# Four-expert ends, GpSimd subtractions and grouped value products in an eight-core transformer kernel

## What was changed

It has three parts. The last expert of ffn0 adds up in banks 0 and 1 instead of 5 and 0, so the wait for the scaling of expert 1 goes; the sums of the second half go to bank 4; and VectorE scales expert 1 one step earlier. GpSimd's subtractions of L1_w1 wait for all eight roundings before the first, and its next three wait for both halves of the low part of ffn0's input. In att0's groups 0 to 2 the value products of key tiles 0, 1 and 3 stand together after the group's last unit instead of after units 7, 10 and 11; the fourth stays in the next group, and group 3 keeps its places.

```diff
-BANKS0 = (4, 5, 6, 5)
+BANKS0 = (4, 5, 6)
 def last_bank(m, part):
-    return (m.bank[BANKS0[-1]], m.bank[0])[part]
+    return m.bank[part]
 def sums_bank(m, part):
-    return (m.bank[7], m.bank[1])[part]
+    return (m.bank[7], m.bank[4])[part]
...
     def second_layer(s):
-        if first and e == E - 1:
-
-            t.wait_ge(sig["scaled"], run * (E - 1) + 2)
...
         if s == 7:
             keep_row(1)
             scale_expert(0)
+            scale_expert(1)
         split_g(s)
     keep_row(2)
-    scale_expert(1)
     keep_row(3)
     scale_expert(2)
...
-AFTER_UNIT = {7: ("values", 0, 0), 10: ("values", 0, 1), 11: ("values", 0, 3)}
+AFTER_UNIT = {7: (0,), 10: (1,), 11: (3,)}
+AFTER_GROUP = (0, 1, 3)
 AFTER_NEXT = {2: ("values", 1, 2), 3: ("gather", 1), 6: ("average", 1)}
...
+            if g == GROUPS - 1:
+                items.extend(("values", g, j) for j in AFTER_UNIT.get(u, ()))
+            elif u == NU - 1:
+                items.extend(("values", g, j) for j in AFTER_GROUP)
...
             def second_low(s):
                 if s == -2:
+                    g.wait_ge(w1_high, 8)
                     for i in range(7):
                         low1(0, i)
                 if s == -1:
+                    g.wait_ge(sigs["ffn0"]["xl"], 2 * HALVES)
                     low1(0, 7)
                     low1(1, 0)
                     low1(1, 1)
```

More of the change, by code:

```diff
@@ L287, in second_layer @@
             t.wait_ge(w.split2, n // w.tiles_per_piece + 1)
-        if first and e == E - 1:
-            t.wait_ge(sig["scaled"], run * (E - 1) + 2)
         ring = s % RING
         rows = [slice((n + k) * P, (n + k + 1) * P) for k in range(PAIR)]
-        parts = [(Y[e], slice(0, S))]
-        if e == E - 1:
+        if e < E - 1:
+            parts = [(Y[e], slice(0, S))]
+        else:
             parts = [(last_bank(m, part), slice(part * HALF, (part + 1) * HALF)) for part in range(HALVES)]
@@ L785, in second @@
             items.append(("second", g, u))
[L786 to L789, removed]
+            if u in AFTER_NEXT and g > 0:
+                what, back, *tile_no = AFTER_NEXT[u]
+                items.append((what, g - back, *tile_no))
+            if g == GROUPS - 1:
+                items.extend(("values", g, j) for j in AFTER_UNIT.get(u, ()))
+            elif u == NU - 1:
+                items.extend(("values", g, j) for j in AFTER_GROUP)
         passed = max(passed, until)
```

## The computation

```python
# LN = layer norm. 4-expert FFN: top 2 of 4, hidden 512. 16-expert FFN: top 2 of 16, hidden 256.
x = x + 0.5 * L0_ffn(LN(x))          # stage ffn0, run 0
x = x + L0_attn(LN(x))               # stage att0: 16 heads of 8, causal
x = x + 0.5 * L0_ffn(LN(x))          # stage ffn0, run 1, same weights
x = x + 0.5 * L1_ffn(LN(x))          # ffn1, run 0
x = x + L1_attn(LN(x))               # att1: one head, rotary
x = x + 0.5 * L1_ffn(LN(x))          # ffn1, run 1

def L0_ffn(x):                       # all four experts are computed, the weights are 0 for two
    for e in range(4):
        h = gelu(xi @ We1[e] + be1[e]); yo = h @ We2[e] + be2[e]
        out = out + yo * combine_w[..., e:e + 1]
def L0_attn(x):
    logits = einsum('bhqd,bhkd->bhqk', q, k) * scale      # then causal mask, softmax
    return einsum('bhqk,bhkd->bhqd', attn, v) @ Wo.T
```

## The kernel as it stood

| what | before |
|---|---|
| time, median of 2 runs | 304.7 us (298.94 and 310.47) |
| profiled execution, its own time | 299.43 us |
| span of the slowest core (core 0) | 297.7 us; the others 293.8 to 296.8 |
| mean granted TensorE clock, core 0 | 0.970 |
| busy, share of the span | PE 90%, PEld 70%, DVE 70%, ACT 60%, POOL 23% |
| chain that ended last, by engine | PE 64%, DVE 19%, ACT 8%, issue 5%, DMA 2%, POOL 1% |

### Its profile

The page is one execution under the profiler, slowest core; times in us unless marked ns, Lnnn a source line. Parts: engine busy times, 40 slices in busy tenths (PEclk is TensorE's granted clock), DMA queues, the critical chain, the costliest instruction groups (busy, mean ns, idle before and its releaser), DMA issues.

```text
span 297.7 us, 4003 instructions; the slowest of 8 cores (293.8 to 297.7 us)
## 1 busy us (share of the span) xinstructions
PE 268.5 (90%) x1494; PEld 207.1 (70%) x1494; DVE 207.1 (70%) x389; ACT 179.7 (60%) x288; POOL 69.9 (23%) x81
## 2 busy tenths in 40 slices
PE   6898967989999967899788989999889999899995
PEld 6686765665666536687586767888676878688874
DVE  3379656798666587366737449989956774798894
ACT  1698911756657746688601797775522559778642
POOL 5035513066222495263331100000011120000000
PEclk9999979999999999599979799999999999999999
DMA  6999200000000000000000000000000000000001
GB/s 116 234 287 319 113 1 2 0 1 0 2 2 0 2 0 0 0 3 0 1 2 0 0 0 2 0 0 0 3 0 0 2 0 0 2 1 0 0 3 35
DMA packets 3540, 8.46 MB, mean 28 GB/s; under 512 B 576, under 2 KB 1856, under 8 KB 3264
## 3 DMA queue, kind: packets, MB, share of 16 engines
q1 hardware_dynamic: 3520, 8.20, 10.0%
HBM read 7.93 MB, written 0.26 MB: 28 GB/s over the span
## 4 chain that ended last, share of the span: by engine, by line
PE 64%; DVE 19%; ACT 8%; issue 5%; DMA 2%; POOL 1%; SPq 0%; ACTq 0%
PE psum L187 7%; PE psum L190 7%; PE psum L193 7%; DVE ffn_gl L704 4%; PE psum L902 4%; PE psum L937 3%; PE psum L459 3%; DVE high_L_w L1636 3%; PE psum L455 2%; PE psum L958 2%; PE psum L301 2%; PE psum L456 2%; PE psum L213 2%; DMA kept_L_w_raw<-in_L_w 2%; PE psum L302 2%
## 5 line engine op out<-in xcount | busy, mean ns | idle before, releaser
L510 ACT ACTIVATE ffn_g<-psum,small_s 128x512 f32<-128x512 f32 x64 | 42.6, 686 | 11.1 <-PE psum L193 10.8
L699 DVE TENSOR_TENSOR ffn_g<-ffn_g,psum 128x1024 f32<-128x1024 f32 x32 | 38.9, 1216 | 13.6 <-PE psum L213 13.4
L517 ACT ACTIVATE ffn_gh<-ffn_g 128x1024 fp32r<-128x1024 f32 x32 | 33.4, 1057 | 17.3 <-DVE ffn_g L699 17.2
L704 DVE TENSOR_TENSOR ffn_gl<-ffn_g,ffn_gh 128x1024 fp32r<-128x1024 f32 (+1 forms) x34 | 39.1, 1156 | 4.5 <-ACT ffn_gh L517 4.5
L190 PE MATMUL psum<-xTh,kept_L_w_low 128*128 128x512 f32 x96 | 39.4, 410 | 0.3 <-DVE kept_L_w_low L1566 0.3
L1105 DVE TENSOR_REDUCE neg_max<-psum 128x2 f32<-128x1024 f32 (+3 forms) x32 | 25.0, 820 | 9.2 <-PE psum L908 9.0
L1048 ACT ACTIVATE probs_pT<-psum 128x512 f32<-128x512 f32 (+1 forms) x48 | 23.2, 527 | 12.7 <-PE psum L937 10.5
L637 DVE TENSOR_TENSOR ffn_gl<-ffn_g,ffn_gh 128x1024 fp32r<-128x1024 f32 x16 | 19.6, 1227 | 14.7 <-ACT ffn_gh L382 14.6
L144 POOL TENSOR_TENSOR ln_rstd<-ln_ve,neg_half 128x2 f32<-128x2 f32 x12 | 8.7, 726 | 84.6 <-DVE ln_ve L100 84.4
L167 ACT ACTIVATE xTh<-psum 128x256 fp32r<-128x256 f32 x12 | 4.4, 382 | 37.6 <-PE psum L157 37.6
L187 PE MATMUL psum<-xTh,high_L_w 128*128 128x512 f32 x64 | 26.1, 408 | 0.9 <-ACT xTh L167 0.9
(11 more groups left out here) (215 smaller groups left out, 572.5 us busy)
## 6 DMA issues: line engine op xcount, KB each, us to landing
kept_L_w_raw<-in_L_w SPq DMA_DIRECT2D x2, 2048.0 KB, 17.4
kept_L_w_raw<-in_L_w SPq DMA_DIRECT2D x8, 256.0 KB, 7.0
cos_sin<-in_cos_sin SPq DMA_DIRECT2D x1, 512.0 KB, 18.8
kept_L_proj_raw<-in_L_proj SPq DMA_DIRECT2D x1, 320.0 KB, 20.3
X_s<-in_X SPq DMA_DIRECT2D x1, 256.0 KB, 3.0
kept_L_qkvo_raw<-in_L_qkvo SPq DMA_DIRECT2D x1, 256.0 KB, 10.6
out<-X_s SPq DMA_DIRECT2D x2, 128.0 KB, 1.8
kept_L_router_raw<-in_L_router SPq DMA_DIRECT2D x1, 128.0 KB, 6.0
```

The lines of the kernel that those rows point to most:

```text
L510: a.activation(m.g[e % G_RING][:, k, :], H[n % HBANKS], ACT.Gelu, bias=w.b1[:, n:n + 1]).then_inc(sig["g_done"], 1)
L517: a.activation(m.gh[e % RING][:, :, :], m.g[e % G_RING][:, :, :], ACT.Copy).then_inc(sig["gh"], 1)
L699: v.tensor_tensor(g, g, row.rearrange("p (o s) -> p o s", o=1).to_broadcast([P, PAIR, S]), ALU.mult).then_inc(sig["scaled"], 1)
L704: v.tensor_tensor(m.gl[e % G_RING][:, :, cols], m.g[e % G_RING][:, :, cols], f32(m.gh[e % RING][:, :, cols]), ALU.subtract).then_inc(sig[" ...
```

## Measured

New time over old: 0.9572, so faster.

| | before | after |
|---|---|---|
| time, median | 299.43 us (298.37 to 310.47, 10 runs) | 288.09 us (285.89 to 303.17, 11 runs) |
| ratio | 1 | 0.9572, 95% interval 0.9544 to 0.9601 |
| span of the slowest core, profiled | 297.7 us | 287.2 us |
| median span of the 8 cores | 295.05 us | 283.35 us |

1 - 0.9572 of 299.43 us is 12.8 us (11.9 to 13.7).

What follows compares the result with a forecast made beforehand. TensorE was taken to bound the kernel where the change acts, except in holes other engines make. 7.0 + 2.7 + 0.8 = 10.5 us off 299 us gave 288.5 us, range 284 to 296.

Steps and rivals of the forecast that it cites:

- The ends of ffn0: End of ffn0 runs 0 and 1: TensorE's 2.81 and 2.76 us waits for VectorE's scaling of expert 1 go; 7.0 us.
- VectorE's last rows as the new limit: Ends of ffn0: VectorE becomes the limit through the last two rows, so no more than 2 x 3.5 us.
- the 3.5 us per run: Each end of ffn0: gain from the closed hole, with 0.7 us put on slow matmuls behind it.
- GpSimd's subtractions kept out of the way of VectorE's roundings and of the norm: End of att0 and the norm behind it: GpSimd and VectorE kept apart stop hindering each other; net 2.7 us.
- the hole in att0: End of att0: roundings shrink well below 8.60 us and TensorE's 2.25 us wait at its last averages goes.
- 1.9 us forecast for the norm: Norm behind att0: two instructions take 2.50 us beside GpSimd, 0.60 us without it; 1.9 us goes.
- about 1.5 us back: Norm behind att0: seven later subtractions stand ahead of its power on GpSimd's queue, costing about 1.5 us.
- The value products put together: att0's value products: fewer tile shape changes save 1.0 us, a lump may starve other engines; counted as 0.8 us.
- 0.15 us for each of six changes between tile shapes: att0's value products: each avoided tile shape change saves perhaps 0.15 us, put at 1.0 us for six.
- the counterweight that the forecast named: att0's value products: a lump of products may starve the other engines by as much as the 1.0 us saved.
- The sum of 10.5 us: Whole kernel: 7.0 + 2.7 + 0.8 = 10.5 us off the undisturbed 299 us.
- The way to slower: ffn0 run 1's power and splits delayed 9.73 us, att0 gaps some 4 us: about 306 us; slower given 0.02.

## Afterwards

### Why the prediction was right, and where a term was wrong

The main cause of the measured 12.8 us is that waits which other engines forced on TensorE are gone at four places, and with them the stretches of halved clock beside them. At each of the two ends of ffn0, TensorE stood still for 2.8 us until VectorE had scaled expert 1; at the end of att0 it waited 2.25 us, and in the norm behind it 1.28 and 0.90 us, for VectorE's work that GpSimd slowed down. The plainest number for it is ffn0 run 1: 43.0 us on core 0 and 34.9 us after, of which 4.0 us is waits and 4.1 us is clock, the latter read from a core of the same execution of before that kept its clock and took 38.9 us. That closing waits brings the clock back is shown by the parts made alone: with VectorE and GpSimd kept apart no core has low clock at that stage's start, with the ends changed none has it at the end, and with both all eight cores run at 1.00 and take the same 34.9 us. At the end of att0 four of eight cores had low clock before and four with GpSimd's first wait taken out of the whole change, but none of the 24 profiled cores of the kernels with that wait.

The forecast was 288.5 us, 10.5 us off; the median measured is 288.09. That the two lie 0.4 us apart is luck: by the ratio the gain is 12.8 us, 2.3 us more than forecast, and of the three terms one was far too small and one too large. Term by term:

- The ends of ffn0, where TensorE would no longer wait for VectorE's scaling of expert 1, forecast as 7.0 us for both, with VectorE's last rows as the new limit: right. The forecast read the wait of both runs as one for VectorE, though the row of run 0 names no releaser; with the wait for that scaling taken out, both holes are gone, so the reading held. The new ends alone gave a ratio of 0.9777 (0.9705 to 0.985), 6.7 us, and the trace after shows the new limit, a wait of 0.69 us for VectorE's copy of a row. At full clock an end is worth only about 2.1 us (38.9 to 36.8 us for the stage), where the forecast counted the whole 2.8 us of the hole; the rest of the 3.5 us per run is clock, for which the forecast put 0.7 us. So the sum was right and its split was not.
- GpSimd's subtractions kept out of the way of VectorE's roundings and of the norm, forecast as 2.7 us net: mis-sized. GpSimd's two waits alone gave 0.9758 (0.9635 to 0.9881), 7.2 us, or 5.4 us by the median span of the cores. Its two gains were sized well: 2.25 us forecast for the hole in att0 and 2.2 measured (67.2 to 65.0 us), 1.9 us forecast for the norm and 1.9 measured (ffn0 run 1 takes 36.8 us with the new ends alone and 34.9 us with GpSimd's waits too). The step that failed was "about 1.5 us back", for seven subtractions standing ahead of the norm's power: with no rounding beside them they took 8.66 us and not 9.73, and GpSimd then stood idle for 0.23 us until the power's operand was ready. And the sum had no term for the clock: at the start of ffn0 run 1 it was 0.57 over 8 us on three cores before and 1.00 on all after, and at the end of att0 a stretch of 3.4 us at 0.5 is gone from four cores.
- The value products put together, forecast as 0.8 us: too much. At full clock att0 went from 65.0 to 64.8 us by them. The forecast's 0.15 us for each of six changes between tile shapes came from no row (and six of them are 0.9 us, not the 1.0 it wrote); the traces show 0.20 us each. The mechanism was there, 0.40 us less per group for the same products and 1.15 us less busy time of TensorE in the stage, but so was the counterweight that the forecast named and did not price high enough: ScalarE's idle time behind the lump went from 0.93 to 1.90 us, and a later wait of TensorE for VectorE from 0.23 to 1.22 us.
- The sum of 10.5 us against 12.8 us: the missing part is in the second term. By the ratios the two large parts made alone add up to 6.7 + 7.2 = 13.9 us, and together, without the grouping, they gave 13.3 us; these intervals are too wide to say whether they overlap. By the median span of the cores, one execution each, they gave 6.9 and 5.4 us alone and 11.9 us together, so there they nearly add up.
- The way to slower, that GpSimd's postponed work delays the norm by 9.73 us, did not come, by the small margin of that 0.23 us.

What is not settled is how many of the 12.8 us are clock. On cores at full clock the stages give 41.1 to 39.0, 67.2 to 64.8 and 38.9 to 34.9 us, 8.5 us of waits in all; the median core gained 295.05 - 283.35 = 11.7 us, which would leave some 3 us for the clock. That is arithmetic across cores and executions. An estimate from the granted clock gives more: its mean over the eight cores went from 0.971 to 0.9875, and 2.9% of 295.05 us less 1.25% of 283.35 us is 5.0 us, not all of which need be on the path that ends last. The one attempt to win the clock alone, with matmuls put into the norm, gave 0.9991 (0.9946 to 1.0037), as the low clock went from the start of the stage and grew at its end.

### What to carry to other kernels

When a VectorE copy or cast and GpSimd's arithmetic run side by side on the on-chip memory, compare one instruction's time with and without the neighbour before counting overlap as free: here 415 ns became 1489 ns, and a wait that starts GpSimd's seven subtractions after the eight roundings did not delay the norm behind them. Price a hole in TensorE's work by more than its length, since the matmuls near it may run at half clock; but part of that gain can be lost again at the next hole as long as it stands. Putting like matmuls together saves TensorE's time and starves its consumers, so look at both brackets before counting it.

### What was not expected of the hardware

- VectorE bore most of the cost of the collision: its eight roundings went from 3.20 to 8.60 us (the median one from 415 to 1489 ns), GpSimd's seven subtractions from 8.66 to 9.73 us.
- The waits beside a fall of the clock were short. At the start of ffn0 run 1 before, TensorE waited 1.28, 0.90 and 0.47 us, and four cores had 0.57 to 0.59 from 118.5 to 126.5 us. Core 6, with waits of 1.29, 0.89 and 0.47 us at the same place, kept a clock of 1.00, as did cores 4 and 7, so the same waits do not always bring it down.
- With the grouped products, low clock turned up in the last third of att0's groups, where none of the kernels with the products apart had it in its profile. The timeline of core 0 after shows what it costs:

```profile
95.18 3.51 PE L960 MATMUL psum<-probs_pT,att_v 128*32 128x512 f32 x24
98.61 0.98 PE L939 MATMUL psum<-kept_qTm,att_kT 128*128 128x512 f32 x3
99.16 0.60 ACT L1050 ACTIVATE probs_pT<-psum 128x512 f32<-128x512 f32 x1 [3.49 <-PE psum L939]
```

  The lump takes 3.51 us and not 1.93, and this core, at 67.4 us for att0, is the slowest of the execution (it has other such stretches too, at the start of ffn0 run 0 and of att0). Two of eight cores had it in the whole change, one of four with the grouping alone, none of eight with the grouping and the new ends but GpSimd's first wait taken out. That the grouping causes it is suspected, not shown.
